# Four FFN matmuls together between two pairs of heads, and a causal mask in 64-row tiles

### What does this kernel compute?

```python
xn = layernorm(x)
q, k, v = rope(heads(xn @ w_attn + b_attn))     # rope by head number, on q and k
scores = where(causal, q @ k.T, -inf)
attn = softmax(scores) * E ** -0.5
s = merge(attn @ v) @ w_proj + b_proj
g = silu((silu(xn @ Wg.T) * (xn @ Wu.T)) @ Wd.T)  # dequantized weights
x = x + s * g
```

### What was edited?

`GATED_AT` now has one entry for each pair: four FFN matmuls behind the first pair of a step, none behind the second, so that PV follows the second pair's maximum. The mask of the maximum is no longer two matmuls of 128 rows but four of 64 rows, in the row tiles that the scores use: for each of the two 64-query halves, one for each head, 128 columns for the first half and 64 for the second. `sel` and `causal` get two copies, in rows 0 to 63 and 64 to 127, the second by DMA at the start; the sync engine's loads of weights stand behind those copies.

```diff
-GATED_AT = [[i] for i in range(3)] + [[3, 4], [5, 6]] + [[i + 2] for i in range(5, NPOS - 2)] + [[], []]
+GATED_AT = [[2 * p + n for n in range(4)] if p % 2 == 0 else [] for p in range(NPOS // 2)]
...
-        identb = sb("identb", [P, P], BF16)
-        causal = sb("causal", [P, P], BF16)
+        causal = sb("causal", [P, 2, P], BF16)
+        sel = sb("sel", [P, 2, P], BF16)
...
             load_x(sp, 0)
+            sp.wait_ge(consts, N_CONSTS)
+            for tile in (sel, causal):
+                sp.dma_start(tile[ROWG:P, :, :], tile[0:ROWG, :, :]).then_inc(mask_in, 16)
...
+            nc.gpsimd.affine_select(out=sel[0:ROWG, :, :], in_=sel[0:ROWG, :, :], compare_op=ALU.not_equal, fill=1.0,
+                                    base=0, pattern=[[-ROWG, 2], [1, P]], channel_multiplier=-1).then_inc(consts, 1)
+            nc.gpsimd.affine_select(out=causal[0:ROWG, :, :], in_=causal[0:ROWG, :, :], compare_op=ALU.is_ge, fill=LOWEST,
+                                    base=0, pattern=[[ROWG, 2], [-1, P]], channel_multiplier=1).then_inc(consts, 1)
-            nc.gpsimd.affine_select(out=causal[:, :], in_=causal[:, :], compare_op=ALU.is_ge, fill=LOWEST,
-                                    base=0, pattern=[[-1, P]], channel_multiplier=1).then_inc(consts, 1)
-            nc.gpsimd.tensor_copy(identb[:, :], ident[:, :]).then_inc(pool_step, 1)
...
             if diag:
-                for r in range(2):
-                    mm = nc.tensor.matmul(dst[:, r, n - P:n], identb[:, :], causal[:, :], start=False, stop=True,
-                                          skip_group_check=True)
+                for half in range(2):
+                    for r in range(2):
+                        at = r * ROWG
+                        mm = nc.tensor.matmul(dst[:, r, n - P + half * ROWG:n], sel[at:at + ROWG, half, :], causal[at:at + ROWG, half, half * ROWG:P],
+                                              start=False, stop=half == 1, skip_group_check=True)
...
-                        for n_f in GATED_AT[2 * p] + GATED_AT[2 * p + 1]:
+                        for n_f in GATED_AT[p]:
                             pe_gated(pe, b, s, n_f // GATED, n_f % GATED, last)
                     if k:
                         pe_pv(pe, b, s, k - 1)
...
+            pe.wait_ge(mask_in, 32)
```

More of the change, by code:

```diff
@@ L214, in build @@
         k_ones = sem("k_ones")
+        mask_in = sem("mask_in")
         wd_scaled = sem("wd_scaled")
@@ L278, in build @@
         FREE = 1
+        N_CONSTS = 3
         block = ctx.enter_context(nc.Block())
@@ L432, in pool_batch @@
                 pool_y(pool, b, u)
-        N_CONSTS = 2
         ROPE_SOURCES = ((wa[:, 0, :], P), (wa[:, 1, :], P), (ba, 1))
@@ L439, in _ @@
             nc.gpsimd.memset(ident[:, :], 0.0).then_inc(pool_step, 1)
-            nc.gpsimd.memset(causal[:, :], 0.0).then_inc(pool_step, 1)
+            nc.gpsimd.memset(sel[0:ROWG, :, :], 0.0).then_inc(pool_step, 1)
+            nc.gpsimd.memset(causal[0:ROWG, :, :], 0.0).then_inc(pool_step, 1)
             nc.gpsimd.memset(one[:, :], 1.0).then_inc(consts, 1)
-            pool.wait_ge(pool_step, 2)
+            pool.wait_ge(pool_step, 3)
+            nc.gpsimd.affine_select(out=sel[0:ROWG, :, :], in_=sel[0:ROWG, :, :], compare_op=ALU.not_equal, fill=1.0,
+                                    base=0, pattern=[[-ROWG, 2], [1, P]], channel_multiplier=-1).then_inc(consts, 1)
+            nc.gpsimd.affine_select(out=causal[0:ROWG, :, :], in_=causal[0:ROWG, :, :], compare_op=ALU.is_ge, fill=LOWEST,
+                                    base=0, pattern=[[ROWG, 2], [-1, P]], channel_multiplier=1).then_inc(consts, 1)
             nc.gpsimd.affine_select(out=ident[:, :], in_=ident[:, :], compare_op=ALU.not_equal, fill=1.0,
                                     base=0, pattern=[[-1, P]], channel_multiplier=1).then_inc(pool_step, 1)
-            nc.gpsimd.affine_select(out=causal[:, :], in_=causal[:, :], compare_op=ALU.is_ge, fill=LOWEST,
-                                    base=0, pattern=[[-1, P]], channel_multiplier=1).then_inc(consts, 1)
-            pool.wait_ge(pool_step, 3)
-            nc.gpsimd.tensor_copy(identb[:, :], ident[:, :]).then_inc(pool_step, 1)
             pool.wait_ge(rope_in, 16 * 4)
```

### What did one profiled run look like?

One profiled execution on the slowest core, in us unless ns is written; L12 is line 12 of the kernel. 1 busy time (PEld: TensorE's weight loads), 2 busy tenths in 40 slices (PEclk: granted clock), 3 DMA queues, 4 the chain that ended last, 5 costly groups with the idle time before them and its releaser, 6 DMA issues.

```text
span 1033.3 us, 18038 instructions
## 1 busy us (share of the span) xinstructions
PE 926.3 (90%) x5768; PEld 500.0 (48%) x5768; DVE 650.9 (63%) x999; ACT 458.9 (44%) x1007; POOL 259.1 (25%) x293
## 2 busy tenths in 40 slices
PE   0877999899998999999999899899999999999996
PEld 0643353444547445463637436353546636353535
DVE  7875766566666676657565685657565765657324
ACT  0401635455451544545452364545454264635371
POOL 6200125212122125212212313312212321122233
PEclk9975999999999899999999899999999999999998
DMA  7342111130202302031211402122111212120001
GB/s 199 112 132 83 32 53 37 32 114 17 89 17 74 99 17 88 16 114 32 73 31 34 135 21 73 31 65 80 39 56 34 92 31 73 32 73 1 2 1 41
DMA packets 41634, 61.42 MB, mean 59 GB/s; under 512 B 10177, under 2 KB 26433, under 8 KB 39490
## 3 DMA queue, kind: packets, MB, share of 16 engines
q1 hardware_dynamic: 41538, 60.20, 19.3%
HBM read 38.68 MB, written 20.97 MB: 58 GB/s over the span
## 4 chain that ended last, share of the span: by engine, by line
PE 63%; DVE 21%; issue 9%; POOL 3%; DMA 2%; SPq 1%; ACT 1%; DVEq 1%; POOLq 0%; ACTq 0%
DVE mx L942 14%; PE bank L718 12%; PE bank L682 12%; PE mb L651 9%; PE bank L694 9%; PE st L752 8%; PE mb L657 5%; PE mb L622 4%; PE bank L811 2%; POOL xin L391 1%; DVE gated L997 1%; SPq L298 1%; DVE o_rows L962 1%; DVE gated L992 1%; DMA qk_parts<-qks 1%
## 5 line engine op out<-in xcount | busy, mean ns | idle before, releaser
L533 ACT ACTIVATE prob<-st 128x512 f32<-128x512 f32 (+3 forms) x768 | 335.7, 492 | 414.7 <-PE st L752 412.1
L942 DVE TENSOR_REDUCE mx<-mb 128x2 f32<-128x768 f32 (+2 forms) x372 | 354.8, 954 | 211.0 <-PE mb L657 145.1
L418 POOL TENSOR_SCALAR_AFFINE_SELECT prob<-prob 128x512 f32<-128x512 f32 x128 | 81.6, 637 | 539.1 <-ACT prob L533 539.0
L651 PE MATMUL mb<-ks,qs 48*128 48x384 f32 (+2 forms) x744 | 154.1, 411 | 42.9 <-DVE mx L942 39.8
L752 PE MATMUL st<-qs,ks 50*128 50x512 f32 (+3 forms) x768 | 171.7, 443 | 4.8 <-DMA qs<-ct 4.4
L752 PEld LDWEIGHTS st<-qs,ks 50*128 50x128 f32 x768 | 72.2, 185 | 191.8 <-issue 96.6
L682 PE MATMUL bank<-prob,vals 128*32 128x512 f32 (+3 forms) x1536 | 163.6, 498 | 0.8 <-POOL prob L418 0.8
L385 POOL TENSOR_TENSOR hid<-gated,hid 128x512 fp32r<-128x512 f32 x64 | 83.7, 1307 | 137.4 <-ACT hid L499 137.4
L651 PEld LDWEIGHTS mb<-ks,qs 48*128 48x128 f32 x744 | 72.2, 191 | 93.1 <-DVE mx L942 86.7
L694 PE MATMUL bank<-wd,hid 128*128 128x256 f32 x768 | 98.1, 289 | 2.7 <-POOL hid L385 2.7
L694 PEld LDWEIGHTS bank<-wd,hid 128*128 128x128 f32 x768 | 97.3, 197 | 4.7 <-issue 3.4
(11 more groups left out here) (129 smaller groups left out, 766.8 us busy)
## 6 DMA issues: line engine op xcount, KB each, us to landing
qk_parts<-qks SPq DMA_DIRECT2D x16, 1024.0 KB, 4.7
qs<-qk_parts SPq DMA_DIRECT2D x192, 64.0 KB, 2.3
ks<-qk_parts SPq DMA_DIRECT2D x192, 64.0 KB, 2.3
xin<-in_L_attn_x SPq DMA_DIRECT2D x8, 1024.0 KB, 6.5
out_y<-xin SPq DMA_DIRECT2D x16, 256.0 KB, 2.2
prob<-in_L_ffn_gate_w SPq DMA_DIRECT2D x1, 1024.0 KB, 7.4
prob<-in_L_ffn_up_w SPq DMA_DIRECT2D x1, 1024.0 KB, 9.8
gacc<-in_L_ffn_down_w SPq DMA_DIRECT2D x1, 1024.0 KB, 4.8
```

Source lines behind the costliest of these rows:

```text
L418: nc.gpsimd.affine_select(out=own, in_=own, compare_op=ALU.is_ge, fill=0.0, base=0, pattern=[[0, GH], [1, P]], channel_multiplier=-1).then ...
L533: nc.scalar.activation(prob[:, k % PR, h, 0:n], bank[BANK_ST + i % NST][:, 0:n], ACT.Exp).then_inc(exp_done, 1)
L651: mm = nc.tensor.matmul(dst[:, r, 0:n], qs[par][at:at + KROWS, pair, i * P:(i + 1) * P], ks[par][at:at + KROWS, pair, c * CH:c * CH + n], ...
L942: nc.vector.tensor_reduce(mx[:, c, :, pair, i], mx_banks(m, first)[:, :, 0:n], AX.X, ALU.max).then_inc(mx_read, 1)
```

### How fast was the old version?

| what | value |
|---|---|
| median of 3 runs | 1039.99 us |
| profiled execution, its own time | 1034.84 us |
| its span in the profile | 1033.3 us |
| TensorE matmul busy | 926.3 us, 90% |
| TensorE weight load busy | 500.0 us, 48% |
| VectorE busy | 650.9 us, 63% |
| ScalarE busy | 458.9 us, 44% |
| GpSimd busy | 259.1 us, 25% |
| chain that ended last | TensorE 63%, VectorE 21%, issue 9% |
| mean granted TensorE clock | 0.968 of full speed |

### What happened to the run time?

Run time went down by 3.2%.

The changed kernel takes 1006.07 us, the median of 4 runs (999.61 to 1009.59); the kernel before takes 1039.89 us beside it. The ratio is 0.968, with a 95% interval of 0.962 to 0.975: 34 us less. The profiled execution took 1003.34 us, its span is 1001.3 us, against 1033.3 before.

What follows compares the result with a forecast made beforehand. The prediction took TensorE as the limit, held up by turnarounds between kinds of matmul and by waits for VectorE's maximum. Its terms: 1040 - 37 (turnaround) - 20 (wait) + 3 = 986 us, range 958 to 1018.

Steps and rivals of the forecast that it cites:

- The turnaround: TensorE draining and loading between kinds of matmul; one FFN block fewer saves 0.2 us a step, 35 to 40 us over 192 steps.
- the sum: Whole-kernel total: 1040 - 37 - 20 + 3 = 986 us.
- The wait for the reduction: Second pair's scores wait on VectorE's 1.23 us maximum; FFN fills the gap, a shorter wait appears; 20 of 34 us kept.
- the half: Half a microsecond of matmul ahead of each of a step's two reductions, which together need 3.6 us.
- The mask: The maximum's mask matmuls, 0.28 us a tile; four smaller ones should cost about as much, 5 us either way.
- The way to the other side: Mask weight loads run serially, 0.2 us more in 256 tiles; VectorE's loop adds nothing beyond turnarounds: about 1050 us; slower 0.06.
- The setup: At the kernel's start, two small transfers are added, off the setup's chain; no separate size given.

### Why was the prediction right?

The time fell inside the range (958 to 1018) and in the direction forecast, by 34 us where 54 were expected. The main cause is the grouping of the FFN matmuls: with it alone, and the old mask, the kernel took 1011.0 us, 27 less. It acts in both ways that were named. TensorE turns around less often between kinds of matmul, and FFN work fills time in which TensorE waited for VectorE to reduce the maxima of a pair of heads. To part the two, both kernels were also run with the reductions cut to 256 columns, so that hardly one is waited for. A batch has four rounds of twelve steps; the fourth gained most. From its first scores to those of its twelfth step it takes:

| kernel | reductions whole | reductions cut to 256 columns | difference |
|---|---|---|---|
| before | 41.9 us | 38.0 us | 3.8 us |
| after | 38.0 us | 35.9 us | 2.1 us |

The eleven steps after hold two FFN matmuls fewer, which moved into the twelfth: some 0.47 us of each gain from before to after is given back there. The last column is the wait, with whatever else a freer VectorE gives.

- **The turnaround** was forecast at 0.2 us a step, 35 to 40 us in all (37 in the sum). The size is right for the step it was read from: with the reductions cut, an unmasked step of 512 columns went from 3.66 to 3.46 us. It isn't right for all 192 steps. A whole third or fourth round gained 1.7 to 2.0 us with the reductions cut, an estimate of 27 to 32 us for 16 rounds, and the whole kernel gained 22 (977.6 to 955.1 us). The last round, which computes no maxima ahead and so no mask on them, agrees: its eleven steps went from 32.6 to 30.4 us in the kernels as they are, 0.47 of it given back in the twelfth.
- **The wait for the reduction** was forecast to give 20 of the 34 us that the trace showed for TensorE's matmuls; no working stood behind the 20. The 34 was mis-sized: with the reductions cut the kernel before took 977.6 us, 60 less. The mechanism was as told: FFN work fills the wait before the second pair, and a new, shorter one appears before the first. In a fourth round 3.8 us became 2.1; over the whole kernel some 11 us were won, the part of the 34 that isn't in the 22 above. The unmasked steps of 512 columns are now bound by VectorE's loop: a reduction begins 1.82 us behind the one before, 3.64 for two, and the steps take 3.54 to 3.65. The forecast said 3.6, though its own terms (twice 1.23 and half a microsecond) make 3.5; the half is 0.59.
- **The mask** was forecast to be worth 5 us either way, and the sum has 3 us of cost that nothing was given for; no run shows such a cost. Alone the mask gave 8.4 us (1029.5 us), on top of the grouping 5 (1011.0 to 1006.1). The step that failed counted its columns on TensorE; what it shortens is the way to the reduction, 0.49 instead of 0.59 us from the maximum's first matmul, and that way lies on the loop that binds the step. The way to the other side, four weight loads one after another at 0.2 us more a tile, did not come: the four take 0.12 us together, the two before took 0.11.
- **The step that failed** is the sum: one kind of step was multiplied by all steps. The fourth rounds gained 13.6 us in the profiled runs, the second rounds only 4.6. There GpSimd also normalizes the next batch; with TensorE faster it came late with the low part of the hidden units, VectorE waited 1.4 us for it, the maxima waited for VectorE, and TensorE's clock was granted at 0.53 in the 2 us behind the wait. With that one subtraction moved ahead on GpSimd the changed kernel took 995.4 us, 11 less by the medians, 6.7 of it seen in the second rounds, while the same move gave the kernel before 2 us, not clear of noise (ratio 0.997, 0.995 to 1.000). In a fourth round too, the step in which VectorE also transposes the output of PV (step 5, counted from 0) gained nothing: 4.3 us before, 4.4 after.
- **The setup** was to gain two small transfers off its chain, and they are off the chain of the changed kernel's setup. The first scores start 0.6 us later in the profiled run, but 0.9 us earlier in that of the reordered kernel, which has the same transfers: no cost shows.

What stays open: why the first rounds lose part of their gain. Their first two steps together take 45.4 us over the four batches, 45.7 before, where those of a fourth round gained 0.75 us each time. In both kernels a reduction is waited for at a batch's start, and the clock is down to 0.50 for some microseconds behind it; no run isolated that.

### What carries over to other kernels?

Where matmuls of different tilings alternate, count the blocks and not only the columns: fewer, longer blocks of one kind save a turnaround each, and the longer block is best put where another engine's answer is awaited. Put small additions, such as a mask, in the tiling of what they are added to, so that the waiting engine gets its input before the turnaround. After such a gain, look in every kind of stretch for the engine that had a little slack: here the third engine down the line, GpSimd, took back 7 to 11 of the 45 us that could be had, and one reorder gave it back.

### What did the hardware show that I had not expected?

The idle time that a trace puts before a matmul can be half of what the wait costs. At one place the row showed 0.23 us, and 0.51 went away when the reduction was cut; in all the row showed 33.9 us, and the cut was worth 60, though a part of that may be VectorE's other work.

A short lack of work is charged twice. TensorE was busy for 0.83 of 2 us, and the clock was granted at 0.53 and 0.62 in the next 4 us, the lower of its two levels (1.2 of 2.4 GHz) for most of that time; in the kernel with the reorder on GpSimd, which has no such wait there, it stayed at 1.00. Such falls do not come alike in every execution: the changed kernel's mean granted clock was 0.945 to 0.961 in runs of 1008.8 to 999.6 us, and its times spread by 10 us.
